# Other PSUM banks for the last groups, new instruction orders at both ends, and seventeen unread matmuls

### What is the reference?

```python
x = x + _L0_xattn_ref(ctx_2048, _layernorm(x), mask_BxS2_ik0, L0_xattn_b)   # 8 heads, 77 keys
x = x + _L0_ffn_ref(_layernorm(x), k0, k1, k2, s0, s1, s2)   # 128 -> 512 -> 512 -> 128, weights are +1 or -1, relu
x = x + _L1_xattn_ref(_layernorm(x), ctx_2048, lens, W_in, b_in, g_res, g_init)   # rmsnorm, W_in, plus a decaying pick of patches
x = x + _L1_ffn_ref(_layernorm(x), W, b, Wg, bg)   # 8 experts of 128 x 128, the best 2 by a softmax gate, weighed
```

### What does the change do?

The arithmetic is the same. Three things differ.

The last groups use other banks: the turned rows and the projection of the last group go to banks 0 and 1 (before, 2 and 3), those of the last but one to 4 and 5, and the last group's third and fourth expert results change places. Groups 13 and 14 now alternate between two pairs of banks for their experts.

The order of the steps is written anew on all five queues (the DMA queue of SyncE, GpSimd, VectorE, ScalarE, TensorE) for about the first eight groups and the last four; the order of the middle is nearly the same. No step is added or left out there.

A new step, `keep_busy`, multiplies a block of 512 columns in bf16 into a PSUM bank that nothing reads afterwards; five calls near the end make 17 such matmuls.

```diff
         def pt(g):
-            return ps[:, 2 if g.n == NG - 1 else 6, :]
+            return ps[:, {NG - 1: 0, NG - 2: 4}.get(g.n, 6), :]
 
         def pp(g):
-            return ps[:, 3 if g.n == NG - 1 else 7, :]
+            return ps[:, {NG - 1: 1, NG - 2: 5}.get(g.n, 7), :]
 
         def pm(g, j):
             b = 6
             if g.n == NG - 1:
-                b = (2, 6, 0, 4)[j]
-            elif g.n == NG - 2:
+                b = (2, 6, 4, 0)[j]
+            elif g.n >= NG - 3:
                 b = (6, 2)[j % 2]
             return ps[:, b:b + 2]
...
 # SyncE, loads
+            load_rows(g[0])
             load_masks()
-            load_rows(g[0])
+            load_rows(g[1])
             load_keys(g[0])
-            load_rows(g[1])
+            mask_rows()
             load_keys(g[1])
-            mask_rows()
+            load_weights()
             load_keys(g[2])
-            load_weights()
+            load_rows(g[2])
+            load_rows(g[3])
             load_keys(g[3])
             plug(g[0])
...
 # GpSimd, start
+            rstd(ln_a, g[0])
+            make_constants()
+            rstd(ln_a, g[1])
             make_values()
-            make_ones()
+            make_signs()
+            a_patch_scale(g[0])
             a_values_in(g[0])
-            rstd(ln_a, g[0])
...
 # ScalarE, start
             load_signs()
+            a_normalise(g[0])
+            a_keys(g[0])
+            a_queries(g[0])
+            a_normalise(g[1])
             a_squares(g[0])
-            a_keys(g[0])
-            a_normalise(g[0])
-            a_squares(g[1])
-            a_queries(g[0])
...
 # TensorE
+            def keep_busy(n, bank, *readers):
+
+                free(*readers)
+                for i in range(n):
+                    pe.matmul(ps[:, bank, :], ident_bf[:], sel[:].rearrange("p n k -> p (n k)")[:, 0:512], start=True, stop=True)
...
+            a_turn_keys(g[0])
             turn_ends()
-            a_turn_keys(g[0])
+            a_turn_rows(g[0])
+            a_scores(g[0], 0)
             count_ends((s_ends, g[0]))
-            a_turn_rows(g[0])
+            a_scores(g[0], 1, (a_max[0], g[0]))
             a_turn_keys(g[1], (s_counts, g[0]))
-            a_scores(g[0], 0)
+            a_turn_rows(g[1])
             turn_mask((a_kT, g[1]))
...
 # TensorE, from the last layers of g[15] to the end
             b_layer(g[15], 8)
-            e_experts(g[13], 2, (c_x3, g[14]), (c_yT, g[14]))
+            e_experts(g[13], 2, (c_weighed, g[13], 1))
             b_last(g[15])
-            e_experts(g[13], 3, (c_weighed, g[13], 3))
-            d_turns(g[14], (c_weighed, g[13], 4))
-            d_gate_scores(g[14])
-            c_turns(g[15], (a_prT[1], g[15]))
-            e_experts(g[14], 0, (c_gd, g[14]))
-            c_project(g[15])
-            e_experts(g[14], 1, (c_x3, g[15]), (c_yT, g[15]))
+            d_turns(g[14], (c_yT, g[14]))
+            e_experts(g[13], 3, (c_weighed, g[13], 2))
+            d_gate_scores(g[14], (c_x3, g[14]))
+            e_experts(g[14], 0, (c_weighed, g[13], 3))
+            keep_busy(3, 1, (b_x2, g[15]))
+            c_turns(g[15], (b_lo, g[15], 9))
+            keep_busy(3, 1)
+            c_project(g[15], (b_x2, g[15]))
+            e_experts(g[14], 1, (c_weighed, g[13], 4))
             e_experts(g[14], 2, (c_weighed, g[14], 1))
             e_experts(g[14], 3, (c_weighed, g[14], 2))
-            d_turns(g[15], (c_weighed, g[14], 4))
-            d_gate_scores(g[15])
-            e_experts(g[15], 0, (c_gd, g[15]))
+            keep_busy(4, 0)
+            d_turns(g[15], (c_yT, g[15]))
+            keep_busy(4, 1)
+            d_gate_scores(g[15], (c_x3, g[15]))
+            keep_busy(3, 0)
+            e_experts(g[15], 0, (c_weighed, g[14], 4))
             e_experts(g[15], 1, (c_weighed, g[14], 3))
-            e_experts(g[15], 2, (b_lo, g[15], 9), (b_x2, g[15]))
-            e_experts(g[15], 3)
+            e_experts(g[15], 2, (c_gd, g[14]))
+            e_experts(g[15], 3, (c_gd, g[15]))
```

More of the change, by code:

```diff
@@ L657, in _ @@
[L657 to L674, removed]
+            a_patch_gain(g[3])
@@ new lines, in _ @@
+            a_patch_normalise(g[4])
+            rstd(ln_d, g[1])
+            rstd(ln_b, g[3])
+            e_add(g[0], 2)
+            e_out(g[0], 2)
+            a_values_in(g[4])
+            rstd(ln_a, g[7])
+            e_add(g[0], 3)
+            a_values_in(g[5])
+            e_out(g[0], 3)
+            a_patch_scale(g[6])
+            e_add(g[1], 0)
+            e_out(g[1], 0)
+            rstd(ln_c, g[2], 1)
+            e_add(g[1], 1)
+            e_out(g[1], 1)
+            a_values_in(g[6])
@@ new lines, in _ @@
+            e_add(g[1], 2)
+            a_patch_gain(g[4])
+            a_patch_normalise(g[5])
+            e_out(g[1], 2)
+            a_patch_scale(g[7])
+            rstd(ln_d, g[2])
+            rstd(ln_b, g[4])
+            rstd(ln_a, g[8])
+            e_add(g[1], 3)
+            e_out(g[1], 3)
+            e_add(g[2], 0)
+            e_out(g[2], 0)
+            rstd(ln_c, g[3], 1)
+            e_add(g[2], 1)
+            e_out(g[2], 1)
+            a_values_in(g[7])
+            e_add(g[2], 2)
@@ new lines, in _ @@
+            a_patch_gain(g[5])
+            a_patch_normalise(g[6])
+            e_out(g[2], 2)
+            for n in range(8, 13):
+                a_patch_scale(g[n])
+                rstd(ln_d, g[n - 5])
+                rstd(ln_b, g[n - 3])
+                rstd(ln_a, g[n + 1])
+                e_add(g[n - 6], 3)
+                e_out(g[n - 6], 3)
+                e_add(g[n - 5], 0)
+                e_out(g[n - 5], 0)
+                rstd(ln_c, g[n - 4], 1)
+                e_add(g[n - 5], 1)
+                e_out(g[n - 5], 1)
+                a_values_in(g[n])
+                e_add(g[n - 5], 2)
+                e_out(g[n - 5], 2)
+                a_patch_gain(g[n - 2])
+                a_patch_normalise(g[n - 1])
@@ new lines, in _ @@
+            a_patch_scale(g[13])
+            rstd(ln_d, g[8])
+            rstd(ln_b, g[10])
+            rstd(ln_a, g[14])
+            e_add(g[7], 3)
+            e_out(g[7], 3)
+            e_add(g[8], 0)
+            e_out(g[8], 0)
+            rstd(ln_c, g[9], 1)
+            e_add(g[8], 1)
+            e_out(g[8], 1)
+            e_add(g[8], 2)
+            a_values_in(g[13])
+            e_out(g[8], 2)
+            a_patch_gain(g[11])
+            a_patch_normalise(g[12])
+            a_patch_scale(g[14])
@@ L701, in _ @@
             rstd(ln_b, g[13])
+            a_patch_gain(g[13])
+            e_add(g[10], 2)
+            e_out(g[10], 2)
             e_add(g[10], 3)
@@ new lines, in _ @@
+            b_high(g[2], 0)
+            a_exponent(g[3], 1)
+            b_high(g[2], 1)
+            b_high(g[2], 2)
+            a_out_copy(g[3])
+            c_normalise(g[1])
+            b_high(g[2], 3)
+            c_turned(g[1])
+            a_queries(g[5])
+            b_high(g[2], 4)
+            a_keys(g[5])
+            a_maxima(g[4])
+            a_decays(g[3])
+            b_high(g[2], 5)
+            a_squares(g[6])
+            d_normalise(g[1])
+            b_high(g[2], 6)
+            a_normalise(g[6])
@@ new lines, in _ @@
+            b_high(g[2], 7)
+            d_turned(g[1])
+            b_normalise(g[3])
+            b_high(g[2], 8)
+            d_gate_exp(g[1])
+            a_exponent(g[4], 0)
+            a_normalise(g[7])
+            b_high(g[3], 0)
+            a_exponent(g[4], 1)
+            b_high(g[3], 1)
+            b_high(g[3], 2)
+            a_decays(g[4])
+            a_out_copy(g[4])
+            c_normalise(g[2])
+            b_high(g[3], 3)
+            c_turned(g[2])
+            b_high(g[3], 4)
@@ new lines, in _ @@
+            a_keys(g[6])
+            a_squares(g[7])
+            a_maxima(g[5])
+            a_queries(g[6])
+            b_high(g[3], 5)
+            a_decays(g[5])
+            a_squares(g[8])
+            b_high(g[3], 6)
+            d_normalise(g[2])
+            b_normalise(g[4])
+            d_turned(g[2])
+            b_high(g[3], 7)
+            b_high(g[3], 8)
+            d_gate_exp(g[2])
+            a_exponent(g[5], 0)
+            a_normalise(g[8])
+            b_high(g[4], 0)
+            a_exponent(g[5], 1)
@@ new lines, in _ @@
+            b_high(g[4], 1)
+            b_high(g[4], 2)
+            a_out_copy(g[5])
+            c_normalise(g[3])
+            a_queries(g[7])
+            b_high(g[4], 3)
+            c_turned(g[3])
+            b_high(g[4], 4)
+            a_keys(g[7])
+            a_maxima(g[6])
+            a_decays(g[6])
+            b_high(g[4], 5)
+            a_squares(g[9])
+            b_high(g[4], 6)
+            d_normalise(g[3])
+            b_normalise(g[5])
+            d_turned(g[3])
+            b_high(g[4], 7)
@@ new lines, in _ @@
+            b_high(g[4], 8)
+            a_normalise(g[9])
+            d_gate_exp(g[3])
+            a_exponent(g[6], 0)
+            b_high(g[5], 0)
```

(232 more changed lines are left out.)

541 lines of the change are left out of this document (272 added, 269 removed).

### What did one profiled run look like?

One profiled execution on the slowest core, in us unless ns is written; L12 is line 12 of the kernel. 1 busy time (PEld: TensorE's weight loads), 2 busy tenths in 40 slices (PEclk: granted clock), 3 DMA queues, 4 the chain that ended last, 5 costly groups with the idle time before them and its releaser, 6 DMA issues.

```text
span 551.5 us, 15070 instructions
## 1 busy us (share of the span) xinstructions
PE 504.6 (92%) x5532; PEld 329.5 (60%) x5532; DVE 429.6 (78%) x1404; ACT 355.7 (64%) x761; POOL 364.2 (66%) x633
## 2 busy tenths in 40 slices
PE   2785898999999999999999999999999999889774
PEld 1565565766666576656676666657665657445531
DVE  7555659888897979797987979797879776865586
ACT  3889567877676867676777768686566565523310
POOL 7874035586868778686868686877758494744554
PEclk9999899999999999999999999999999999999888
DMA  7331001010110101010101001000000000000000
GB/s 167 95 76 43 1 20 50 2 49 21 29 42 20 49 4 49 21 49 22 50 20 49 23 26 44 21 26 3 26 2 8 20 1 22 1 20 1 21 19 19
DMA packets 28503, 16.98 MB, mean 31 GB/s; under 512 B 3687, under 2 KB 28429, under 8 KB 28430
## 3 DMA queue, kind: packets, MB, share of 16 engines
q1 hardware_dynamic: 26670, 15.57, 10.3%
q10 hardware_dynamic: 1760, 0.46, 0.4%
HBM read 11.74 MB, written 4.24 MB: 29 GB/s over the span
## 4 chain that ended last, share of the span: by engine, by line
PE 81%; DVE 7%; ACT 4%; issue 2%; POOL 0%; DVEq 0%; ACTq 0%; POOLq 0%
PE ps L1991 20%; PE ps L1939 20%; PE ps L1884 6%; PE ps L1950 5%; PE ps L1827 5%; PE ps L1901 5%; PE ps L1932 4%; PE ps L1969 3%; PE ps L1970 3%; PE ps L1909 2%; PE ps L1859 2%; DVE weighed L977 2%; PE ps L1982 2%; ACT xn L1480 2%; PE ps L1888 1%
## 5 line engine op out<-in xcount | busy, mean ns | idle before, releaser
L608 POOL TENSOR_TENSOR sum<-weighed 128x512 f32<-128x512 f32 x60 | 76.2, 1270 | 100.3 <-DVE weighed L977 100.3
L1991 PE MATMUL ps<-w_moeT,y4T 128*128 128x512 f32 x256 | 127.3, 624 | 1.5 <-DVE xd L923 0.8
L1939 PE MATMUL ps<-h,w 128*128 128x512 f16 x512 | 118.3, 380 | 2.2 <-DVE att L879 1.2
L977 DVE TENSOR_TENSOR weighed<-ps,wgt 128x1024 f32<-128x1024 f32 x64 | 77.8, 1219 | 42.2 <-PE ps L1991 41.3
L1569 ACT ACTIVATE h<-ps 128x512 f16<-128x512 f32 x128 | 73.7, 591 | 54.2 <-PE ps L1939 33.9
L900 DVE SCALAR_TENSOR_TENSOR h<-ps,h 128x512 f16<-128x512 f32 x128 | 84.7, 681 | 20.1 <-ACT h L1569 20.1
L1939 PEld LDWEIGHTS ps<-h,w 128*128 128x128 f16 x512 | 47.9, 98 | 57.3 <-issue 4.1
L1535 ACT ACTIVATE prT<-ps,maskT 77x1024 f32<-77x1024 f32 x64 | 67.4, 1102 | 16.6 <-PE ps L1888 16.6
L1991 PEld LDWEIGHTS ps<-w_moeT,y4T 128*128 128x128 f32 x256 | 46.7, 195 | 44.7 <-issue 36.9
L560 POOL TENSOR_TENSOR rs<-ve,neg_half 128x4 f32<-128x4 f32 x64 | 65.9, 1030 | 8.7
L848 DVE TENSOR_REDUCE mx<-ps 128x8 f32<-128x616 f32 x64 | 47.7, 786 | 6.3 <-PE ps L1859 6.1
(11 more groups left out here) (169 smaller groups left out, 981.8 us busy)
## 6 DMA issues: line engine op xcount, KB each, us to landing
cx<-in_ctx SPq DMA_DIRECT2D x16, 308.0 KB
xa<-in_x SPq DMA_DIRECT2D x16, 256.0 KB, 3.0
out_x<-xo SPq DMA_DIRECT2D x16, 256.0 KB, 2.3
plugs<-plug_d SPq DMA_DIRECT2D x16, 77.0 KB
nat<-in_L_ffn_W SPq DMA_DIRECT2D x1, 512.0 KB
k_u<-in_L_ffn_k ACTq DMA_DIRECT2D x1, 256.0 KB, 4.8
k_u<-in_L_ffn_k ACTq DMA_DIRECT2D x1, 128.0 KB, 2.5
k_u<-in_L_ffn_k ACTq DMA_DIRECT2D x1, 64.0 KB, 5.6
```

What stands on the lines that cost most here:

```text
L608: nc.gpsimd.tensor_tensor(sum4[:], both[:, 0:4 * D], both[:, 4 * D:8 * D], ALU.add).then_inc(c_sum4.sem, 1)
L977: nc.vector.tensor_tensor(weighed[:, j % 2, :].rearrange("p (e d) -> p e d", e=E), pm(g, j).rearrange("p b (e d) -> p (b e) d", d=D), wgt[ ...
L1939: last = pe.matmul(pb(g, k), w2[:, i, c * 128:(c + 1) * 128], h1[:, g.p, part, i, :], start=(i == 0 and part == 0), stop=(i == FC - 1 and ...
L1991: last = pe.matmul(pm(g, j)[:, half, :], y4T[:, g.p, j * S:(j + 1) * S], w_moeT[:, half * 512:(half + 1) * 512], start=True, stop=True)
```

### What were the times without the change?

| what | value |
|---|---|
| median of 3 runs | 553.19 us (551.71 to 553.41) |
| time of the profiled execution | 553.28 us |
| its span in the profile | 551.5 us |
| PE busy | 504.6 us (92%), 5532 instructions |
| VectorE, ScalarE, GpSimd busy | 429.6, 355.7 and 364.2 us |
| share of PE in the chain that ended last | 81% |
| moved by DMA | 16.98 MB, mean 31 GB/s |

### What was expected?

The prediction took TensorE as full from 75 to 480 us, with gains only at the ends, where it waits for other engines. 3.2 + 1.1 + 2.0 + 1.2 - 0.5 = 7.0 us less, from 553.2 to 546.2 us, between 540.5 and 552.

### What happened to the run time?

New time over old: 0.9762, so faster.

The changed kernel took 539.22 us (median of 4 runs, 538.97 to 539.47), the one before 552.45 us beside it: 13.2 us less, a ratio of 0.9762 (95% interval 0.9737 to 0.9787). The profiled execution has a span of 537.2 us, where that of before has 551.5.

What follows compares the result with a forecast made beforehand.

Steps and rivals of the forecast that it cites:

- the slow expert matmuls: Near the end, expert instructions ran slower than at full clock; extra matmuls holding the clock would give back 1.1 and 2.0 us.
- the last group's wait for its own gate: Between 531.5 and 534.70 us: the last group's first experts no longer wait, writing other banks; 1.2 of 3.2 us counted.
- the stretch from 75 to 480 us: Middle of the kernel: TensorE busy 401.19 of 405 us, order nearly unchanged, so nothing to be had there.
- 1.1 us for the experts of g[14]: At 519 us: four expert instructions take 2.81 us, 1.72 at full clock; extra matmuls holding the clock give back 1.1 us.
- 0.5 us for their own time: Near the end: the seventeen unread matmuls cost 3.7 us, nearly all in gaps, so 0.5 us was charged.
- the second term: At the end: the last group's first eight experts take 5.41 us, 3.44 at full clock; a held clock gives back 2.0 us.
- 3.2 us from idle time that goes: At the start: a fifth of TensorE's 16.1 us idle time goes through earlier first rows and a lighter early ScalarE list.

### Why was the prediction wrong in its size?

The prediction said faster by 7.0 us, to 546.2, and not under 540.5; the kernel became 13.2 us faster, 539.2.

**The main cause.** The new order of the last three or four groups, with the banks that permit it, takes TensorE's waits for VectorE away. Given to the kernel before from about g[5] on, without the new start and without the unread matmuls, it took 542.3 us instead of 553.1: 10.8 us (ratio 0.9785, 0.9753 to 0.9818). From the last product of the layers of g[12] to that of g[15], with the same steps done, the profiled kernel needed 73.4 us instead of 80.2 (78.6 in two runs with the old order in which the clock did not fall there), and TensorE's idle time there fell from 5.8 to 0.8 us. The rest of that 10.8 us lies behind the last layers: 38.6 us where it was 41.8.

**The step that failed: where the gain at the end was looked for.** The prediction priced the last 40 us alone, by the slow expert matmuls and by the last group's wait for its own gate, and took the stretch from 75 to 480 us for full, with nothing to be had there, on the word of a mean of 401.19 us busy in 405. That mean hid three waits of 1.6 us together between 470 and 474 us, and the stretch from 480 to 510 us was not looked at, where TensorE waited 2.0 us for a residual and 1.0 us for a layer's low part, and half a clock followed the first. What the sum left out is the 5 us of idle time named above, more than any term that was in the sum.

**Why an order of VectorE's steps can do that.** Moving two gate steps of g[13] on VectorE back ahead of the residual of g[14], and nothing else, made the changed kernel 6.8 us slower, 546.0 us: a wait of 5.28 us on TensorE and a stretch at a granted clock of 0.53 behind it, about half of the full clock, so the lower level of 1.2 GHz. TensorE's layers of the last group follow each other only through VectorE's low parts (the low half of each layer's result, which VectorE makes), and TensorE keeps its order, so it cannot fill the gap with other work. In that run the residual came 5.2 us later: 3.1 us are the two gate steps, and the rest is VectorE's wait for gate scores, which the new order of TensorE makes behind the layers of g[14] and the old one ahead of their last product. So the two engines' orders have to fit each other. Moving the residual alone ahead, in the order of before with the new banks, gained nothing: 553.3 us, as the gate, the weighing and the statistics, 4.9 us together, then stood between two later layers and TensorE waited 4.5 us there. So it is the whole order, VectorE's and TensorE's experts between the layers, that pays; which engine's share is how large stays open.

**The banks.** The prediction counted 1.2 us for the last group's experts that need not wait for their gate. The new banks with the order of before took 550.2 us instead of 553.1 (ratio 0.9948, 0.9926 to 0.9970), 2.9 us. TensorE's waits for weighings fell from 3.8 to 0.5 us, of which 2.7 us came back as waits for normalised rows. The wait for the gate went, and the last group's sixteen expert matmuls, which came to 8.83 us before, took 7.11 us. The 10.8 us of the new end hold these banks too; what share is theirs there was not run. The banks also make the new order possible: on the old ones TensorE and VectorE would wait for each other at the turning of g[14]'s rows, which was reasoned from the steps and not run.

**The unread matmuls.** The prediction gave them 1.1 us for the experts of g[14] and 2.0 us for the last group's experts, both at half clock before, less 0.5 us for their own time: 2.6 us. The size came out, but the second term by luck. Without the unread matmuls the changed kernel took 541.5 us, 2.3 us more, and the clock was 0.66 from 510 to 515 us, where it stays at 1.00 with them. But the last group's experts took 7.11 us without any of them, both in the changed kernel and with the new banks on the order of before, and still 8.69 us with seventeen unread matmuls on the old order and banks (8.83 us without). So those 2.0 us go with the banks, by the traces with the waits that they remove; what the unread matmuls hold is the clock for the last group's projection and the experts of g[14] right behind it. The Trainium skill (TensorE: Matmul & The Clock Gate, HAM oscillation — how this bites in real kernels) says that waits between bursts of matmuls can bring the clock back to half. The trace agrees: the wait of 5.28 us, with the two gate steps moved back, was followed by 0.53.

**The start.** The prediction expected 3.2 us from idle time that goes. The start's new order alone took 550.3 us instead of 552.8, 2.5 us, but its interval (0.9941 to 1.0002) reaches no change. At the last product of g[12]'s layers it was 3.2 us ahead, so the size is near there; the mechanism was wrong. TensorE's idle time up to the last product of g[0]'s layers did not fall, it is 77.02 - 52.20 = 24.8 us before and 72.49 - 46.91 = 25.6 us after. Its busy time fell, as it ran the same steps at full clock sooner, yet up to 40 us the clock is not the cause either: with nineteen unread matmuls in the old start the score products took 0.71 us at 22 us instead of 1.26, and that product came only 0.4 us earlier (551.7 us, ratio 0.9992, 0.9968 to 1.0017). From 40 to 45 us the clock was 0.50 in that run, so what it costs there is not shown. What shrank is ScalarE's busy time up to that product, 53.8 to 47.6 us, and with it the time of the product, 77.0 to 72.5 us; that the one caused the other is read from the traces and was not tested alone. The middle takes 1.7 us of it back; squares and decays that were put off have to be done there, which is the likely reason.

The parts, run by themselves, come to 10.8 + 2.5 + 2.3 = 15.6 us where the whole is 13.2. One on top of the other they come to less: the new end alone took 542.3 us, with the new start 541.5, with the unread matmuls 539.2, so the start added only 0.8 us there. These three differences are 13.9 us, and the other 0.7 us is the difference of the kernel before beside them (553.14 and 552.45). How much of the start's 2.5 us is noise is not settled: executions of one kernel differ by up to 4 us (550.75 to 554.78 for the one before), and the profiled executions with the new end have spans of 541.2 us with the old start and 538.3 with the new one.

### What carries over to other kernels?

Where an engine is busy for 99% of a long stretch, read the last group or two of that stretch by themselves before calling it full: a mean hides the place where the pipeline runs out of other groups. There, what counts is which step the other engine does next, and the steps that let the busy engine go on should stand ahead of those that only consume its results; test a new order as a whole, as one step moved alone may only shift the wait. Before putting a slow start down to the clock of the idle engine, add work that warms it and see whether the first group's work ends sooner, and whether the clock stays up until then.

### What did the runs show of the hardware?

In the profile of before, the granted clock from 493.5 to 496.9 us was 0.55, right after TensorE's wait of 2.0 us. In the run with the new start and the old end the same wait of 2.0 us was there, and the clock stayed at 1.00 until g[15]'s mark; that stretch took 78.62 us instead of 80.15. So a wait of that length was followed by half a clock in one execution and not in another; the stretches differ by 1.5 us.

In the first 46 us of before, TensorE's steps took about twice what they took later: the score products 1.26 us at 23 us and 0.69 us at 46.8, the turns of one group 1.97 us at 42 us and 1.09 us at 66. The page's row of the clock shows 9s for all of that time. With unread matmuls in the start the same turns at 42 us took 1.97 us as well, and there the granted clock from 40 to 45 us is 0.50. At the start of a trace the instructions' own times tell more of the clock than that row.
